# Other places in the queue for the down matmuls beside a GRU recurrence

## The edit

`beside(first, count)` is called at places 0 (between high and low matmuls of the reset gate's gain part), 1 (between high and low of the update gate), 2 (after the update gate, count 2), 4 (between high and low of the candidate), 5 (after the candidate) and 6 (between high and low of the kept part). Before, the six down matmuls of a step stand at places 0, 1, 2 (two), 4 and 5. After, they stand at places 1, 2 (two), 5 (two) and 6. Their order, number and operands stay.

```diff
--- before.py
+++ after.py
@@ -850,6 +850,7 @@
                         ins.then_inc(tile_mm, 1)
 
                 backs = [(4, 6), (5, 2)]
+                down_at = {1: (0, 1), 2: (1, 2), 5: (3, 2), 6: (5, 1)}
                 share_of_x(0, 0, 48)
                 for i in range(NC2):
                     for par in range(2):
@@ -870,8 +871,9 @@
                                         if n == 0 and c + 1 >= LEAD:
                                             pe.wait_ge(xl_done, K * (c + 1 - LEAD + 1))
                                         share_of_x(c + 1, n, min(n + count, 48))
-                                if st >= 2 and first < 6 and LEAD <= c + 3 < NT:
-                                    down(c + 3, 6 * (st - 2) + first, count)
+                                if st >= 2 and first in down_at and LEAD <= c + 3 < NT:
+                                    d0, nd = down_at[first]
+                                    down(c + 3, 6 * (st - 2) + d0, nd)
                                 if (st, first) in backs and LEAD <= c + 2 < NT:
                                     x_back(c + 2, backs.index((st, first)))
 
```

## What the kernel has to compute

```python
def step(h, xs):                       # 256 times, one after the other
    xzt, xrt, xht = xs                 # x1 @ W_z, x1 @ W_r, x1 @ W
    z = sigmoid(xzt + h @ U_z + vz)
    r = sigmoid(xrt + h @ U_r + vr)    # reset gate
    hh = tanh(xht + r * h @ U + vh)    # candidate
    h_new = (1.0 - z) * h + z * hh
    return (h_new, h_new)
```

## The kernel as it stood

| | |
|---|---|
| time, median of 3 | 1362.71 us |
| profiled execution: its own time | 1362.25 us |
| its span in the profile | 1360.1 us |
| TensorE (PE) busy | 1232.5 us, 91% |
| weight loads (PEld) busy | 935.7 us, 69% |
| VectorE (DVE) busy | 1013.7 us, 75% |
| ScalarE (ACT) busy | 623.8 us, 46% |
| mean granted TensorE clock | 0.942 |

### Profiler output for the unedited kernel

The page is one execution under the profiler, slowest core; times in us unless marked ns, Lnnn a source line. Parts: engine busy times, 40 slices in busy tenths (PEclk is TensorE's granted clock), DMA queues, the critical chain, the costliest instruction groups (busy, mean ns, idle before and its releaser), DMA issues. The chain is left out here.

```text
span 1360.1 us, 46218 instructions
## 1 busy us (share of the span) xinstructions
PE 1232.5 (91%) x19397; PEld 935.7 (69%) x19397; DVE 1013.7 (75%) x4233; ACT 623.8 (46%) x1923; POOL 209.1 (15%) x174
## 2 busy tenths in 40 slices
PE   5799999238999999999999999956999999999996
PEld 3344444127889888888889888842866866867865
DVE  7667999956888888888888888874466566566562
ACT  0256936623455555454545553323444444445442
POOL 0000000000000000000000000014455355355323
PEclk9899999659999999999999999857999999999998
DMA  6000000022000000000000000239466596475412
GB/s 222 3 1 1 0 1 0 0 86 68 20 27 23 27 27 27 23 27 27 23 27 27 24 27 20 77 106 192 69 143 130 72 154 137 67 153 126 78 20 35
DMA packets 102864, 78.88 MB, mean 58 GB/s; under 512 B 53888, under 2 KB 95232, under 8 KB 102400
## 3 DMA queue, kind: packets, MB, share of 16 engines
q1 hardware_dynamic: 85456, 52.26, 14.1%
q0 software_dynamic: 15360, 21.31, 10.7%
q10 hardware_dynamic: 1840, 2.36, 0.5%
HBM read 44.97 MB, written 20.45 MB: 48 GB/s over the span
## 5 line engine op out<-in xcount | busy, mean ns | idle before, releaser
L1318 PE MATMUL ex_ps_f<-all_shared,all_ewh_fc 128*128 128x512 f16 (+1 forms) x768 | 197.8, 345 | 18.8 <-DMA all_shared<-ex_got 18.8
L346 PE MATMUL gu_ps_p<-all_x0h,all_shared 128*128 128x512 f16 x576 | 172.7, 382 | 6.9 <-DVE all_x0l L448 6.9
L1276 POOL DMA_INDIRECT ex_got<-state_rows,all_gidx x80 | 80.0, 999 | 642.0 <-POOLq L1112 618.0
L1331 PE MATMUL ex_ps_y<-all_ewl_pj,ex_Gh 128*128 128x256 f16 x640 | 174.5, 273 | 0.0
L1331 PE MATMUL ex_ps_y<-all_ewh_pj,ex_Gl 128*128 128x256 f16 x640 | 174.4, 273 | 0.0
L1331 PE MATMUL ex_ps_y<-all_ewh_pj,ex_Gh 128*128 128x256 f16 x640 | 174.4, 273 | 0.0
L1358 ACT ACTIVATE ex_gel<-ex_ps_f,all_fcb 128x512 f32<-128x512 f32 (+1 forms) x192 | 118.0, 615 | 102.3 <-PE ex_ps_f L1318 101.1
L1287 POOL DMA_INDIRECT out_dram<-ex_y,all_sidx x80 | 125.0, 1562 | 208.8 <-ACT ex_y L1369 206.7
L826 PE MATMUL gru_ps_d<-gru_qh,all_shared 128*128 128x128 f16 x672 | 148.6, 221 | 0.0
L1318 PE MATMUL ex_ps_f<-all_shared,all_ewl_fc 128*128 128x512 f16 (+1 forms) x384 | 132.4, 345 | 0.0
L1318 PEld LDWEIGHTS ex_ps_f<-all_shared,all_ewh_fc 128*128 128x128 f16 x768 | 75.3, 98 | 82.3 <-DMA all_shared<-ex_got 19.1
(11 more groups left out here) (217 smaller groups left out, 3912.9 us busy)
## 6 DMA issues: line engine op xcount, KB each, us to landing
all_wst_fc<-in_c_fc_dram SPq DMA_DIRECT2D x8, 1024.0 KB, 6.4
all_wst_pj<-in_c_proj_dram SPq DMA_DIRECT2D x8, 1024.0 KB, 11.1
state_rows<-gru_rows SPq DMA_DIRECT2D x33, 128.0 KB, 1.7
lg_xin<-in_xT_dram SPq DMA_DIRECT2D x8, 512.0 KB, 6.9
gru_xin<-in_xT_dram SPq DMA_DIRECT2D x28, 128.0 KB, 2.2
out_dram<-gru_xrows SPq DMA_DIRECT2D x28, 128.0 KB, 1.7
all_shared<-in_iota_dram SPq DMA_DIRECT2D x1, 2048.0 KB, 7.4
out_dram<-all_cst SPq DMA_DIRECT2D x20, 64.0 KB, 2.0
```

Of the source, the lines that this page charges most:

```text
L346: ins = pe.matmul(ps[bank][:], w, x, start=(n == 0), stop=(n == 3 * K - 1))
L1276: pool.indirect_dma_start(out=got[p][:, t], out_offset=None, in_=table, in_offset=bass.IndirectOffsetOnAxis(ap=gidx[:, n:n + 1], axis=0))\
L1318: ins = pe.matmul(ps_f[u % RFC][:, 0:nt * P], w, x, start=(n == 0), stop=(n == 3 * K - 1))
L1331: ins = pe.matmul(ps_y[t % 2][:, 0:D], x[gb][:, k, cs], w[p][1][:, k], start=(n == 0), stop=(n == 3 * HM - 1))
```

## Measured

New time over old: 0.9982, so close to no change.

The kernel after takes 1360.76 us against 1362.79 us before (medians of 20 runs each). The ratio is 0.9982, with a 95% interval of 0.9975 to 0.9989; on 1362.8 us that is 1.5 to 3.4 us less. The profiled execution took 1361.84 us, its span is 1359.7 us. The ratio leaves out one run of the kernel before, 1454.32 us, and is not the quotient of the two medians, which are 2.0 us apart.

The account below looks back on a forecast made before the run. The prediction took the serial recurrence between TensorE, ScalarE and VectorE, period some 2.2 us, as the bound. It summed 1362.7 - 1.4 - 0.3 = 1361.0 us, with 1358.0 to 1363.6 in 8 of 10 cases.

Parts of the forecast that it names:

- At the old places the operand releases the low matmuls: Before the reset gate's and candidate's low matmuls: operand arrives just when the down matmul ends, so the change frees nothing.
- The step with the transposition is bound by the queue: Candidate of one step per tile, behind a transposition of x1: low matmuls come 0.05 us earlier, 28 x 0.05 = 1.4 us.
- The few steps at the lower clock: Steps where each 128-column matmul takes longer: estimated to give another 0.3 us.
- The new places mostly fit into the idle time before the gain matmuls: Before the next step's gain matmuls: 0.11 us more per step mostly fits weight loads' idle time of 0.14 each.
- the reset gate's emptied place give back what does not fit: Place before the reset gate's low matmuls: where the added 0.11 us per step doesn't fit, this free place returns it.
- The sum: Whole kernel: 1362.7 - 1.4 - 0.3 = 1361.0 us, within 0.2%.
- The strongest way to slower: Closed gap delays gain matmuls 0.03 us in all 168 steps, not given back: adds 5 us, 1366 us; slower 0.08.

## Looking back

### Why the prediction was right in its main step and low in one term

In this kernel a tile is eight time steps of a GRU, and the low matmuls of each gate wait for an operand from VectorE. The change takes one down matmul (128 columns, work that the step does not need) from the place before the reset gate's low matmuls and one from the place before the candidate's, in 168 steps, and puts both behind the candidate. The kernel went from 1362.79 to 1360.76 us, ratio 0.9982 (0.9975 to 0.9989). Two causes of like size make the gain. At full clock it is one step of eight: step 5 of a tile, where a transposition stands ahead of the candidate, fell from 2.279 to 2.229 us, 1.4 us over 28 tiles. The other is the stretches of 3.4 us in which the granted clock is at its half level, 1.2 GHz: in the traces of the two kernels they cost 3.4 us before and 1.3 after, because each costs less and because there are fewer.

- **At the old places the operand releases the low matmuls, so that an empty place frees nothing: right at full clock.** In the kernel after VectorE finished the candidate's low operand at 537.31 us and the low matmuls started at 537.37, with a hole in front of them where the down matmul had been. The median of this distance was 0.06 us in each step of a tile before and after, but for the candidate of step 5. With two down matmuls per step left out altogether an ordinary step still took 2.202 us, against 2.201 before. Freed queue time of 0.11 us in each of 168 steps, 18 us in all, bought nothing there.
- **The step with the transposition is bound by the queue and gives 28 x 0.05 = 1.4 us: right, in 27 tiles.** The first of the 28 tiles has no transposition, and its step 5 stayed at 2.20 to 2.21 us; in the other 27 the step fell from 2.282 to 2.230, which is 1.4 us all the same. With the candidate's matmul moved in that step alone, the step fell to 2.227 us and the kernel's ratio was 0.9986 (0.9975 to 0.9997). With the transposition itself moved behind the candidate, and all down matmuls where they were, the step fell to 2.201 us, which shows why only this step cared: the transposition made the queue late by 0.09 us, and the change takes back the 0.05 of one matmul.
- **The few steps at the lower clock give another 0.3 us: this is the term that was sized too small.** The prediction gave no working for it. The traces have 4 to 8 such stretches in these 28 tiles. In them a down matmul held the queue for 0.11 us; the reset gate's low matmuls of step 2 started 0.13 us after their operand had ended, not 0.06, and the candidate's 0.41. The change takes these to 0.06 and 0.30. A stretch cost 0.41 to 0.52 us before and 0.30 after (less where it begins in the middle of step 0), so five stretches give 0.9 us. With the change in step 2 alone, where the stretches fall, seven of eight cost 0.31 to 0.35 us. "TensorE: Matmul & The Clock Gate" of the Trainium skill, section "Back-to-back issue gap", gives the isolated gap between matmuls of N columns as N/1.2 ns cold and N/2.4 + 2.5 ns warm, by estimate 107 and 56 ns for 128. For a stream of weight loads and matmuls that section of the Trainium skill gives about 81 ns at 128 columns. Each matmul here has its own weight load, and the traces agree with the first pair, at 0.11 and 0.05 to 0.06 us, and not with the 81 ns.
- **That the change could alter the number of these stretches was no part of the prediction.** The mean granted clock was 0.945 over 20 executions of the kernel after and 0.942 over 43 of the kernel before; with the change in all steps but step 5 it was 0.946. As an estimate, 0.003 of 1360 us at half clock is 2.4 stretches fewer, and at 0.48 us each 1.2 us. It fits that the change in all steps but step 5 had a ratio of 0.9987 (0.9977 to 0.9997) although step 5 stayed at 2.27 us, and that the change in step 2 alone, with its clock at 0.942, had 0.9998 (0.9987 to 1.0009).
- **The new places mostly fit into the idle time before the gain matmuls: right, with a small loss.** The gain matmuls are the first of the next step. The weight loads' idle time ahead of them fell from 25.8 to 14.2 us over some 180 steps and did not vanish. The prediction had the reset gate's emptied place give back what does not fit, and put the rest at nothing; the other steps rose from 2.201 to 2.204 and 2.206 us in the two traces of the kernel after, 0.3 to 0.7 us in all. With two down matmuls left out and the gap open again they were at 2.202, so it is the new places that cost this; by which wait was not tried.
- **The sum.** 1.4 us, 0.9 us and 1.2 us, less 0.3 to 0.7 us given back, make 2.8 to 3.2 us less. The prediction said 1.7; measured were 2.0 between the medians and 1.5 to 3.4 by the interval. That the forecast came so close owes something to luck: it left out gains of about 1.8 us at the lower clock and a loss of 0.3 to 0.7 us, and the median lies below the sum of the parts. The strongest way to slower, a delay of 0.03 us per step before the gain matmuls, did not come.

What stays open is why a filled gap before the gain matmuls goes with fewer low-clock stretches. The two kernels with the gap filled in most steps have a mean clock of 0.945 and 0.946, and none of the others is above 0.943; a test in which something else fills the gap was not run.

### What to carry to other kernels

Before moving filler work out of a critical slot, compare two times in the trace: when the operand of the waiting instruction ends (plus the usual 0.06 us here) and when the queue reaches it. Where they coincide, the filler is free, and taking it away only makes a hole; look for the odd step in which something else has made the queue late, and move that. Do the same reading once more in a stretch at the lower clock: a 128-column matmul held the queue for 0.11 us there instead of 0.06, while VectorE's instruction kept its 0.19. Compare the mean granted clock over all executions too, and not only in the one that was traced: here the traced execution had 0.941, at the low end of 20 (0.941 to 0.948), and the mean was 0.945.

### What the runs showed of the hardware

- The way from the end of a VectorE instruction to the start of the low matmul that waits for it was 0.06 us wherever the queue was not late, at both clock levels (537.31 to 537.37; 500.48 to 500.54).
- The low-clock stretches lasted 3.41 us each, and in every trace those in tiles 1 to 28 began in step 0 or 1 of a tile, 72 or 89 us apart for the most part, which is four or five tiles of 17.9 us (in the kernel before at 339, 410, 499, 571, 642, 714 and 803 us). TensorE was busy for 0.95 of the microsecond ahead of the one at 499, and from 330 to 836 us no gap between its records was longer than 0.18 us, so no long wait preceded them.
- The same matmuls in other places changed how often the clock fell: mean granted clock 0.945 with TensorE's records busy for 490.1 us of the stretch from 340 to 836 us, 0.942 with 482.4.
- Matmuls of 128 columns with a weight load each start 0.055 to 0.056 us apart at full clock and 0.106 to 0.108 at half (48 in a row, from 313.91 us, in the kernel before).
